# A decoder layer on eight cores: cross attention's mask and padding move into the stacked operands

### Which function is being tuned?

```python
x = x + attn(layernorm(x))        # 16 heads of 32, one k/v head, causal
x = x + xattn(layernorm(x), ctx)  # 32 heads of 16, 8 k/v groups
    scores = einsum('bgrqd,bgkd->bgrqk', q, k) / sqrt(16)
    scores = where(causal_mask, -inf, scores)    # one 256x256 mask for all
    scores = where(padding_mask, -inf, scores)   # one row of 256 per batch
    w = softmax(scores); out = (w @ v) @ Wo.T + bo
x = x + ffn(layernorm(x))         # 512 -> 2048, gelu, -> 512
```

### Which lines change?

The cross stacks get 114 rows: rows 0 to 63 hold an identity (queries) against the mask of 64 queries (keys), rows 64 to 111 the three parts, row 112 ones against the padding, row 113 the shift against ones. A key stack therefore exists for each half of a query tile, and query rows are kept by halves of 64. Cross maxima are taken from rows 0 to 112 of the stacks in two matmuls of 256 columns for each unit, cross scores from all 114 rows in two matmuls of 256 columns, and both mask products and the padding bias go. VectorE takes the cross maxima by a plain reduction. ScalarE fills the masks into the key stacks once. One key stack and one query stack serve both batches. The parts are spilled to DRAM three times in stacked order, by query tile, and stacked by one transfer; the shift is written to its row straight from SBUF. The loading of x, biases, masks and weights is put into another order, and all five lists of steps are new.

```diff
-CROSS_STACK = 97
+HALF = 64
+FIRST_PART, PAD_ROW, CROSS_SHIFT_ROW = HALF, HALF + 48, HALF + 49
...
-load_chunk 0-1, load_x 0, load_biases C, load_chunk 2, load_biases S, load_x 1, load_chunk 3, load_pad 0, load_chunk 4, stack_k S0,
+load_x 0, load_chunk 0-2, load_biases S, load_x 1, load_chunk 3-4, stack_k S0, load_out_bias S, load_out_bias C, spill_q S0.0,
...
-set_ones 0-1, root S0, bias_residual S0.0, root S1, split_low 3, bias_residual S0.1, bias_residual S1.0-1, query_mask 0-1, split_low 4-9,
+root S0, root S1, split_low 3, bias_residual S0.0-1, bias_residual S1.0-1, split_low 4-5, set_ones 0, split_low 6-9, root C0,
...
 TENSOR_ORDER = """
...
-shift_turn C0.0, max_unit C0.18-19, out_project S1.1, score_unit C0.0-1, max_unit C0.20-21, v_project C1, score_unit C0.2, max_unit C0.22,
+shift_turn S1.1, turn C0.0-1, values_group S1.0, q_project C0.0-1, score_unit S1.4, k_project C1, score_unit S1.5-11, values_group S1.1-2,
+out_project S1.0, max_unit C0.0-16, out_project S1.1, shift_turn C0.0, max_unit C0.17-18, v_project C1, max_unit C0.19, score_unit C0.0,
...
+score_unit C0.16-22, values_group C0.4, score_unit C0.23-28, values_group C0.5-6, score_unit C0.29, max_unit C1.0-1, score_unit C0.30-31,
+max_unit C1.2-15, values_group C0.7, shift_turn C1.0, out_project C0.0, max_unit C1.16, score_unit C1.0-1, max_unit C1.17-18,
...
-            def spill_q(A, m):
+            def spill_q(A, m, t):
                 sp.wait_ge(A.q_lo, DC * (m + 1))
-                for part in range(2):
-                    for t in range(NT):
-                        sp.dma_start(A.q_rows[m, part, t], q_parts[m][part][:, :, t * P:(t + 1) * P].bitcast(F32)).then_inc(A.q_spilled[m], 16)
+                for row, part in enumerate((0, 1, 0)):
+                    sp.dma_start(A.q_rows[m, t, row].rearrange("d g n -> g d n"), by_tile(q_parts[m][part])[:, t, :].bitcast(F32)).then_inc(A.q_spilled[m][t], 16)
...
-                for part, row in ((0, 0), (1, 1), (0, 2)):
-                    sp.dma_start(A.q_stack[m][row * A.HD:(row + 1) * A.HD, t, :, :].rearrange("d (g c) q -> d g (c q)", c=DC).bitcast(F32),
-                                 A.q_rows[m, part, t].rearrange("(g d) c q -> d g (c q)", d=A.HD)).then_inc(A.q_stacked[m][t], 16)
+                rows = A.q_stack[m][A.first_part:A.first_part + 3 * A.HD, t]
+                rows = rows.rearrange("d h q -> d (h q)") if A.causal else rows.rearrange("d g h n -> d (g h n)")
+                sp.dma_start(rows.bitcast(F32), A.q_rows[m, t].rearrange("r d g n -> (r d) (g n)")).then_inc(A.q_stacked[m][t], 16)
...
+                    sp.dma_start(A.k_stack[m][A.first_part:A.first_part + 3 * A.HD, t, :, :, :].rearrange("d h g s -> d h (g s)").bitcast(F32),
+                                 spread(A.k_rows[m].rearrange("r d n -> (r d) n"), 2)).then_inc(A.k_stacked[m][t], 16)
...
-            def spill_shift(A, m, t):
...
+            def stack_shift(A, m, t):
                 sp.wait_ge(A.shift_t_done, NT * m + t + 1)
...
+                sp.dma_start(row.bitcast(F32), A.shift_t[:, t, :].bitcast(F32)).then_inc(A.shift_stacked[m][t], 16)
...
-            def clear_stack(t):
+            def mark_queries(t):
                 pool.wait_ge(SELF.score_ready, SELF.NU * (t + 1))
-                pool.memset(CROSS.q_stack[0][:, t, :, :].bitcast(F32), 0.0).then_inc(stack_cleared, 1)
+                pool.tensor_copy(CROSS.q_stack[0][0:HALF, t, :, :, :].rearrange("r g h (c q) -> r (g h c) q", c=DC), spread(ident[0:HALF, 0:HALF], 2 * CROSS.NH)).then_inc(queries_marked, 1)
...
-                pad = 0.0 if A.causal else padc_f[:, m * NT + kt:m * NT + kt + 1]
-                act.activation(probs[:, place, u % 4, :], score_bank(A, m, u)[1][:, :], ACT.Exp, bias=pad, scale=A.scale).then_inc(A.exp_done, 1)
+                act.activation(probs[:, place, u % 4, :], score_bank(A, m, u)[1][:, :], ACT.Exp, bias=0.0, scale=A.scale).then_inc(A.exp_done, 1)
...
+            def fill_masks(t, h):
+                act.wait_ge(consts_set, CONSTS)
+                act.wait_ge(stacks_set, t + 1)
+                act.activation(CROSS.k_stack[0][0:HALF, t, h, :, :], spread(mask_rows[:, 2 * t + h, :], CROSS.NB), ACT.Copy).then_inc(masks_filled, 1)
...
-                    dve.memset(gate[:, u % 4:u % 4 + 1], 0.0)
-                    for j in range(nb):
-                        one = scores[:, j * width:(j + 1) * width]
-                        mx = dve.tensor_tensor_reduce(one, one, mask_q[m][:, qt, :], 1.0, -FLOOR, ALU.add, ALU.max, A.row_max[:, qt, blk + j, c:c + 1])
-                    mx.then_inc(A.max_done, 1)
+                    _, h, g = A.max_units[u]
+                    nb, row_max = 2, A.row_max[:, qt, g, h, :]
+                dve.tensor_reduce(row_max, scores[:, :].rearrange("p (b k) -> p b k", b=nb), AX.X, ALU.max).then_inc(A.max_done, 1)
...
-                mm = pe.matmul(out, q_parts[m][0][:, c, qt * P:(qt + 1) * P], A.k_blocks[m][:, blk:blk + nb, 0:width], start=True, stop=not A.causal)
...
+                    if (h, g) == (0, 0):
+                        pe.wait_ge(A.k_stacked[m][qt], 16 * 2)
+                        pe.wait_ge(A.q_stacked[m][qt], 16)
...
+                    for pair in range(2):
+                        mm = pe.matmul(out[:, pair * S:(pair + 1) * S], A.q_stack[m][0:PAD_ROW + 1, qt, g, h, pair * P:(pair + 1) * P],
+                                       A.k_stack[m][0:PAD_ROW + 1, qt, h, g, :], start=True, stop=True)
...
-                mm = pe.matmul(out, A.k_stack[m][0:A.stack, 0 if A.causal else g, kt * P:(kt + 1) * P],
-                               A.q_stack[m][:, qt, g * DC:(g + 1) * DC, :], start=True, stop=not masked)
-                if masked:
-                    mm = pe.matmul(out, ident16[:, :], spread(A.mask_k0[:, kt, qt * P:(qt + 1) * P], DC), start=False, stop=True)
...
+                    for h in range(2):
+                        mm = pe.matmul(out[:, h * S:(h + 1) * S], A.k_stack[m][:, qt, h, g, kt * P:(kt + 1) * P], A.q_stack[m][:, qt, g, h, :], start=True, stop=True)
```

More of the change, by code:

```diff
@@ L56, in __init__ @@
         self.VD = head_dim * self.KB
-        self.stack = SHIFT_ROW + 1 if causal else CROSS_STACK
+        self.first_part, self.shift_row = (0, SHIFT_ROW) if causal else (FIRST_PART, CROSS_SHIFT_ROW)
+        self.stack = self.shift_row + 1
         self.scale = float(head_dim) ** -0.5
@@ L62, in __init__ @@
         for qt in range(NT):
-            width = P * (qt + 1) if causal else S
+            width = P * (qt + 1)
             n = 512 // width
-            self.max_units += [(qt, c, b, n, width) for c in range(DC) for b in range(0, self.NB, n)]
+            if causal:
+                self.max_units += [(qt, c, b, n, width) for c in range(DC) for b in range(0, self.NB, n)]
+            else:
+                self.max_units += [(qt, h, g) for h in range(2) for g in range(self.NB)]
         self.groups = []
@@ L105 @@
+bias_residual C0.0, set_ones 1, mark_queries 0, bias_residual C0.1, mark_queries 1, root C1, split_low 10, bias_residual C1.0-1,
+split_low 11, head_low C0.0, split_low 12-14, head_low C0.1, split_low 15-17, ffn_root 0.0.1, split_low 18-21, ffn_root 1.0-1,
+split_low 22-27
 """
 SCALAR_ORDER = """
-turned_high S0.0, split_high 0, turned_high S0.1, split_high 1-2, k_high S0, v_bias S0, q_high S0.0, split_high 3, q_high S0.1,
-turned_high S1.0-1, k_high S1, shift_copy S0.0, v_bias S1, split_high 4-5, shift_copy S0.1, q_high S1.0-1, exponential S0.0-5,
@@ L109 @@
[L109 to L116, removed]
@@ L117 @@
-gelu 4-6, head_high C1.1, split_high 21-22, gelu 7-8, split_high 23, gelu 9-10, ffn_turned 2-3, gelu 11-16, split_high 24, gelu 17,
-split_high 25, gelu 18-23, split_high 26-27, gelu 24-27
+split_high 0, turned_high S0.0-1, split_high 1-2, k_high S0, v_bias S0, q_high S0.0, split_high 3, q_high S0.1, turned_high S1.0,
+split_high 4, shift_copy S0.0, turned_high S1.1, k_high S1, v_bias S1, shift_copy S0.1, split_high 5, q_high S1.0-1, exponential S0.0-5,
+split_high 6, exponential S0.6-10, head_high S0.0, exponential S0.11, split_high 7, shift_copy S1.0, head_high S0.1, split_high 8,
@@ new lines @@
+k_high C0, split_high 9, v_bias C0, exponential S1.0-3, shift_copy S1.1, turned_high C0.0-1, fill_masks 0.0, q_high C0.0-1,
+exponential S1.4-10, head_high S1.0, exponential S1.11, k_high C1, fill_masks 0.1, fill_masks 1.0, head_high S1.1, fill_masks 1.1,
+shift_copy C0.0, v_bias C1, exponential C0.0-5, split_high 10, exponential C0.6-8, turned_high C1.0, exponential C0.9-10, turned_high C1.1,
+exponential C0.11, split_high 11, exponential C0.12-14, shift_copy C0.1, q_high C1.0-1, exponential C0.15-28, head_high C0.0,
@@ new lines @@
+exponential C0.29, split_high 12, exponential C0.30-31, split_high 13, shift_copy C1.0, exponential C1.0-5, split_high 14,
+exponential C1.6-7, split_high 15, head_high C0.1, exponential C1.8-13, split_high 16, shift_copy C1.1, exponential C1.14-15,
```

(117 more changed lines are left out.)

267 lines of the change are left out of this document (111 added, 156 removed).

### What does the profiler show before the change?

The page is one execution under the profiler, slowest core; times in us unless marked ns, Lnnn a source line. Parts: engine busy times, 40 slices in busy tenths (PEclk is TensorE's granted clock), DMA queues, the critical chain, the costliest instruction groups (busy, mean ns, idle before and its releaser), DMA issues.

```text
span 259.2 us, 4004 instructions; the slowest of 8 cores (255.0 to 259.2 us)
## 1 busy us (share of the span) xinstructions
PE 236.4 (91%) x1346; PEld 162.7 (63%) x1346; DVE 160.2 (62%) x540; ACT 118.7 (46%) x198; POOL 117.7 (45%) x94
## 2 busy tenths in 40 slices
PE   6289999799889989899999999899989999999992
PEld 6288679343657644565934444454569888988881
DVE  2278793855656797899199989538137462333325
ACT  1052443447242530276456658769954442616200
POOL 8921848233649633052950012685353760424203
PEclk9869999979999999999999999999999999999998
DMA  6970085976267575391207774523451342050004
GB/s 159 260 225 18 21 226 147 256 228 149 95 210 155 112 176 71 79 135 18 86 8 194 88 155 50 162 91 92 151 149 52 94 114 81 3 162 0 3 0 162
DMA packets 26100, 30.03 MB, mean 116 GB/s; under 512 B 3544, under 2 KB 15448, under 8 KB 26072
## 3 DMA queue, kind: packets, MB, share of 16 engines
q1 hardware_dynamic: 26080, 29.78, 45.8%
HBM read 23.71 MB, written 5.87 MB: 114 GB/s over the span
## 4 chain that ended last, share of the span: by engine, by line
PE 60%; DVE 20%; issue 8%; POOL 5%; DMA 3%; SPq 2%; ACT 1%; DVEq 0%; POOLq 0%; ACTq 0%
PE proj L896 16%; PE up L1059 10%; PE down L1075 10%; DVE max L793 7%; PE score L1001 4%; DVE cross_row_max L793 4%; PE heads_ps L1026 4%; PE max L973 3%; PE score L1004 3%; PE sums_ps L1026 3%; DMA self_q_stack<-self_q_rows 2%; PE proj L908 2%; POOL cross_k_stack L511 1%; POOL cross_k_stack L509 1%; PE proj L928 1%
## 5 line engine op out<-in xcount | busy, mean ns | idle before, releaser
L793 DVE CUSTOM_DVE_ANT_0 max<-max,mask_q 128x256 f32<-128x256 f32 x128 | 49.9, 456 | 2.2 <-issue 2.1
L643 ACT ACTIVATE probs<-score,padc_f 128x512 f32<-128x512 f32 x56 | 37.3, 691 | 16.7 <-PE score L1004 14.6
L866 DVE CAST hid<-h 128x256 fp32r<-128x256 f16 (+1 forms) x28 | 18.3, 666 | 28.8 <-ACT h L670 17.0
L1059 PE MATMUL up<-xf,w0r 128*128 128x256 f32 (+1 forms) x224 | 32.1, 299 | 1.1 <-ACT h L670 1.1
L538 POOL TENSOR_TENSOR w0r<-stage,w0r 128x1024 fp32r<-128x1024 f32 x8 | 19.5, 2440 | 29.1 <-ACT w0r L589 29.1
L1059 PEld LDWEIGHTS up<-xf,w0r 128*128 128x128 f32 x224 | 29.8, 190 | 3.9 <-issue 2.1
L973 PE MATMUL max<-cross_k_blocks,q 128*128 128x512 f32 x64 | 29.5, 485 | 2.0 <-DVE cross_row_max L793 1.5
L1075 PE MATMUL down<-w1r,hid 128*128 128x512 f32 x128 | 31.1, 393 | 0.0
L670 ACT ACTIVATE h<-up,bias 128x256 f16<-128x256 f32 (+1 forms) x28 | 13.8, 502 | 29.8 <-PE up L1059 22.7
L1075 PEld LDWEIGHTS down<-w1r,hid 128*128 128x128 f32 x128 | 23.5, 188 | 5.1 <-DVE hid L866 0.5
L538 POOL TENSOR_TENSOR w1r<-stage,w1r 128x1024 fp32r<-128x1024 f32 x8 | 19.2, 2406 | 16.4 <-ACT w1r L589 16.4
(11 more groups left out here) (142 smaller groups left out, 385.8 us busy)
## 6 DMA issues: line engine op xcount, KB each, us to landing
stage<-in_w SPq DMA_DIRECT2D x16, 512.0 KB, 4.2
self_q_stack<-self_q_rows SPq DMA_DIRECT2D x12, 256.0 KB, 5.6
cross_q_stack<-cross_q_rows SPq DMA_DIRECT2D x12, 256.0 KB, 6.2
self_q_rows<-q SPq DMA_DIRECT2D x8, 256.0 KB, 3.6
cross_q_rows<-q SPq DMA_DIRECT2D x8, 256.0 KB, 3.0
probs<-in_self_wq SPq DMA_DIRECT2D x2, 512.0 KB, 5.8
x_keep<-in_x SPq DMA_DIRECT2D x4, 256.0 KB, 6.7
stage<-in_ctx_t SPq DMA_DIRECT2D x2, 512.0 KB, 7.4
```

Of the source, the lines that this page charges most:

```text
L643: act.activation(probs[:, place, u % 4, :], score_bank(A, m, u)[1][:, :], ACT.Exp, bias=pad, scale=A.scale).then_inc(A.exp_done, 1)
L793: mx = dve.tensor_tensor_reduce(one, one, mask_q[m][:, qt, :], 1.0, -FLOOR, ALU.add, ALU.max, A.row_max[:, qt, blk + j, c:c + 1])
L866: dve.tensor_copy(hid[:, n % RING, cols], h16[:, n % 2, cols]).then_inc(hid_ready, 1)
L1059: mm = pe.matmul(up_ps[n % 2][:, t0 * P:t1 * P], w0r[f // 4 % 3][h][:, k, f % 4 * P:(f % 4 + 1) * P], xf[:, k, t0 * P:t1 * P], start=(k == ...
```

### How long did it take before?

| what | before |
| --- | --- |
| median time | 260.7 us (260.5 to 263.48) |
| profiled execution's own time | 260.99 us |
| its span on the slowest core | 259.2 us (cores: 255.0 to 259.2) |
| TensorE busy | 236.4 us (91%) |
| VectorE busy | 160.2 us (62%) |
| ScalarE busy | 118.7 us (46%) |
| GpSimd busy | 117.7 us (45%) |
| bytes moved by DMA | 30.03 MB |
| chain that ended last | PE 60%, DVE 20%, issue 8%, POOL 5%, DMA 3% |

### What happened to the run time?

Slower: a run takes 12.0% more time than it did.

The changed kernel took 292.99 us (median; 291.73 to 294.48) beside 262.09 us for the kernel before on the same chip: the ratio is 1.1204, with a 95% interval from 1.1091 to 1.1316. (A ratio counts fast executions only; here it leaves out one of the kernel before, of 265.23 us.) It is slower by 31 us, and the forecast of 247 us had the wrong sign.

The account below looks back on a forecast made before the run. The prediction took TensorE to fill most of the span, with VectorE's scan of the maxima pacing the cross stage. Savings of 6 + 4 + 4 + 3 less a 4 us charge gave 13 us, so 247 us, range 238 to 257 us.

Parts of the forecast that it names:

- One transfer for the self queries, with the shifts written directly, saves 3 us: Self query stacking and shifts: one stacking transfer, and shifts spared one trip through DRAM, were to save 3 us together.
- The later start of the cross maxima costs 4 us: Cross stage: maxima need spilled and stacked queries, and the second batch waits for the shared stacks; charged 4 us.
- The cheaper maximum saves 6 us: Cross stage, VectorE: a plain reduction (0.685 us) for each unit's 0.78 us of scans, about 0.09 us less, 6 us in all.
- The mask products save 4 us: Cross stage, TensorE: 21.9 us of mask products go, but much lay under VectorE's scans, so 4 us were counted.
- The start gains 4 us: Kernel start: the root goes ahead of four GpSimd fills of 1.8 us and x loads first; 4 us, as weights must still arrive.
- The strongest way to a slower kernel, both batches exposed behind their stacking, 266 us: Cross stage: both batches wait some 9 us each for spill and stacking, ending at 266 us; slower by over 2% had chance 0.10.
- The lower clock as the cause by itself: Rival explanation in the follow-up: mean granted clock 0.89 against 0.98 before; straight spills would then stay within 2 us of 293.

### Why was the prediction wrong?

The main cause of the slowdown is the turned destination of the spills, the writes of the query and key parts to DRAM from which the stacks are loaded. The new spill writes to DRAM with the head groups outermost, 4 in the self stage and 8 in the cross stage, and ran at 0.26 of the 16 DMA engines (95 GB/s) in the self stage, where the old one had filled them (275 GB/s). With only the order of the written rows put back, in the same transfers and bytes, the kernel took 268.43 us in place of 292.99: 24.6 of the 31 us. With straight spills (each part written as it lies, and turned only when it is loaded into the stack) it took 269.66 us. The rest is that the cross maxima wait for the stacks. With straight spills and the maxima read from a constant tile, so that they wait for no stack, it took 263.69 us, a ratio of 1.0035 to the kernel before. The constant tile also spares the maxima the wait for the masks and the identity rows in the stacks; in the changed kernel it was the stacked queries that came last, for their transfer was issued at 107.46 us, took 7.6 us to land, and the first cross maximum started at 115.19 us.

Where the 24 us arise is seen from five marks, each from the trace of its kernel (us from its span's start); the last three columns are the runs just named, in that order:

| | before | changed | rows unturned | straight spills | straight, maxima at hand |
| --- | --- | --- | --- | --- | --- |
| first self score | 45.4 | 46.7 | 39.9 | 38.5 | 38.7 |
| cross queries projected from | 79.8 | 89.7 | 71.2 | 68.2 | 68.1 |
| first cross maximum | 85.6 | 115.2 | 95.2 | 93.1 | 87.1 |
| feed-forward part from | 189.5 | 220.4 | 196.6 | 198.2 | 191.8 |
| span | 259.2 | 290.0 | 266.2 | 267.9 | 261.6 |

Between the changed kernel and the one with unturned rows, 6.7 us part at the first self score, 18.4 us at the cross query projection, 20.0 us at the first cross maximum and 23.8 us at the feed-forward part. So three quarters arise in the self stage, which the change to the cross stacks is not about: there the slow spills first hold back the first self stack, and then the load of the cross query weights, for which ScalarE, VectorE and TensorE wait one behind the other (TensorE for 9.5 us before one of the last self maxima).

The forecast was 260.7 - (6 + 4 + 4 + 3 - 4) us, which is 247.7 us, given as 247. Point by point:

- *One transfer for the self queries, with the shifts written directly, saves 3 us.* This is the step that failed. I counted stacking transfers and overlooked the spill that the one transfer requires. Its sign was wrong: writing the spills turned cost 18.4 us by the cross query projection, more than the gain at the start, and 24.6 us in all.
- *The later start of the cross maxima costs 4 us.* Right in mechanism, too small. I priced it from the landing of the stacking transfer (6.2 us for 256 KB; 7.8 us were measured for 768 KB) and gave the spill before it nothing of its own in the sum. In the changed kernel the first cross maximum came 17.8 us after the first cross spill was issued (97.42 to 115.19 us). Taking the wait away gave 6.0 us with straight spills (269.66 to 263.69 us) and 9.0 us with turned ones (292.99 to 284.00 us).
- *The cheaper maximum saves 6 us.* The scan of a unit went from 0.78 us to 0.686 us as forecast, but in the first row of cross maxima nothing was gained. There (116.00 to 127.12 us) a reduction started every 0.79 us, while in the kernel before, at full overlap with the scores, units followed each other every 0.77 us (149.51, 150.30, 151.07, 151.83 us). What took the gain away is the lower clock, as is shown below.
- *The mask products save 4 us.* They are gone, but TensorE's busy time rose from 236.4 to 243.6 us. Cross maxima and scores are each split into two matmuls now, and matmuls ran longer at the lower clock: a cross maximum's took 0.408 us in the mean, and 0.278 us at the fastest. No run put the mask products back alone, so what their removal is worth was not measured.
- *The start gains 4 us.* Right, and more: the self query projection began 7.3 us earlier (14.79 in place of 22.11 us).
- *The strongest way to a slower kernel, both batches exposed behind their stacking, 266 us.* The direction was the one that came, by another cause: exposed stacking explains 6 to 9 us, not 31.

The lower clock as the cause by itself is not borne out: no run changed the clock alone, but with the rows unturned the mean clock of the dies rose from 0.89 to 0.93 and the time fell by 24.6 us; and with straight spills and the maxima from a constant tile the kernel was level with the one before though its clock was 0.95 and not 0.98. The clock falls where TensorE idles and in the row of maxima after it:

```profile
109.00:115.00 6.00, 0.00 (x0) 0.00 (x0) 0.63 (x1) 2.43 (x2) 0.00 (x0) 0.67 0.75 146
115.20:128.00 12.80, 10.90 (x33) 7.99 (x33) 9.91 (x16) 0.00 (x0) 0.00 (x0) 0.50 0.48 96
```

(These are busy time of TensorE, its weight loads, VectorE, ScalarE and GpSimd, then the granted clock, the DMA share and GB/s.) TensorE did nothing from 109 to 115 us, and the granted clock of the next stretch is 0.50, the lower level of 1.2 GHz. That has a price. In the run with straight spills and the maxima from a constant tile the clock is 1.00 from 88.0 to 93.5 us and 0.50 from 94.6 to 99.1 us; it fell within the first row of cross maxima, after TensorE had been busy for 3.9 of the 5.5 us:

```profile
92.53 1.10 PE L1010 MATMUL max<-at_hand 128*128 128x256 f32 x4 [0.18 <-DVE cross_row_max L817]
93.81 1.40 PE L1010 MATMUL max<-at_hand 128*128 128x256 f32 x4 [0.18 <-DVE cross_row_max L817]
95.39 1.40 PE L1010 MATMUL max<-at_hand 128*128 128x256 f32 x4 [0.18 <-DVE cross_row_max L817]
```

Each line is the matmuls of two units. Pairs follow each other every 1.28 us at clock 1.00, where VectorE's reductions run without a gap, and every 1.58 us at clock 0.50, where VectorE stands 0.28 us before each pair. So the low clock costs 0.15 us for each unit, more than the 0.09 us by which the maximum had become cheaper, and an estimated 2.4 us in the 16 units of a query tile.

What stays open: in the run that is level with the kernel before (263.69 us), cross queries are projected 11.7 us earlier than before (68.1 against 79.8 us), and that lead is gone at the feed-forward part (191.8 against 189.5 us), though the mask products are out. Between these two marks TensorE was busy for 111.3 us at a mean granted clock of 0.88, in the kernel before for 105.7 us at 1.00. The new order runs maxima without scores beside them and scores without maxima; how much of the lead goes to that order, and how much to the shared stacks of the two batches or the clock, no run here separates. Two runs put the maxima from a constant tile among the self scores again, by the lists of the kernel before for TensorE, VectorE and ScalarE, and took 316.08 us with turned and 294.38 us with straight spills; in the second TensorE waited up to 17.4 us for shifts that stood in the DMA queue, whose list was still that of the change.

### What carries over to other kernels?

When several transfers are merged into one, cost the transfer that prepares its source as well: here a turned store whose outermost dimension was 4 or 8 took back more than the merging was to save. Look at the DMA share of the stretch in which it runs; a share near 4/16 or 8/16 with a single kind of transfer in flight says that three quarters or half of the engines idle. Where lists run in order, ask what stands behind a slow issue: here it was a weight load for another stage, and three engines waited for it in turn.

### What did the runs show of the hardware?

What a store moved went with its outermost dimension: 102 GB/s at a DMA share of 0.26 with 4 groups (62 to 64 us of the changed kernel), 201 GB/s at 0.52 with 8 groups (103.5 to 104.5 us there), and 387 GB/s at 1.03 unturned, with 128 rows (48 to 49 us of the run with unturned rows). By these rows that is an estimated 24 to 26 GB/s for each engine at work.

Slow transfers also held their issuer. A self spill of 256 KB left SyncE in 0.33 to 0.65 us when unturned (six in 3.08 us). Turned, six took 8.22 us: 0.52 to 0.57 us for each of the first three, and 1.24, 2.77 and 2.34 us for the others, behind which the loads were late in being issued and not only in landing. The longest of all twelve took 4.68 us.

VectorE was also held up by GpSimd's new copy into the query stack, in the timeline of the changed kernel:

```profile
101.61 3.59 POOL L549 CAST cross_q_stack<-ident 64x4096 fp32r<-64x4096 f32 x1 [5.22 <-PE score L1035]
102.08 3.67 DVE L868 TENSOR_TENSOR ht<-heads,ht 128x512 fp32r<-128x512 f32 x1 [4.68 <-ACT ht L675]
```

The subtraction takes 0.69 us elsewhere (the median of six), and here 3.67 us, until 0.55 us after the copy ended. The Trainium skill ("SBUF — State Buffer", the rules on running VectorE and GpSimd together) states that a VectorE operation with two operands in SBUF is blocked for the whole of a GpSimd operation that reads SBUF and was issued first; this pair agrees. It lay ahead of a wait for the stacks, and no run took it away, so what it costs was not measured.
